# A fixed two-unit round as TensorE's order in attention, and a quantiser comparison moved three score tiles back

## The edit

Tables and rules for TensorE's order are replaced by two strings. `OPENING` lists the order up to the sixteenth step of the shifted products; `ROUND` is then repeated and covers two units: 16 tiles (T), 8 shifted products (S), 8 near parts (N), 4 value steps (V), 2 maxima (M) and 2 group sums (Q). A letter whose work is all done is skipped. Banks of the three-bank rotation follow the new order. On VectorE the comparison of a quantised chunk no longer follows its scale directly: three score tiles' maxima stand between them.

```diff
-FILL_TILES = range(UNIT, 4 * UNIT)
-FILL_STEPS = 6
-LAST_MAX_STEP = 56
-LAG = 6
-MAX_AT = (0, 3, 3, 3) + (4,) * (NP - 4)
-
-AHEAD = ((0, 13), (4, 25), (8, 34), (12, 42), (32, 84), (T * NP, 148))
+OPENING = ("vTTTvTvTTvTTFpMppTFTFpTFpTFpTF"
+           "STFNTFTFSTFTFNTFMSTFNTFTFSTFTFNTF"
+           "STFQNTFMSTFNTTSTNVTSTNVTQSTMNVTSTNVTSTNTSTNTQSTNTMSTNTSTNVTSTNVT")
+
+ROUND = "STNVTTMSNQSTTNVTSNTTSNTSMNTSTQVNTTSTNVTT"
+
+OVER_AFTER = 3
...
-SUM_AT = {(3 + b, 2): b for b in range(STEPS)}
...
+def tensor_order():
+
+    order, done = [], {letter: 0 for letter in "TSNVMQFvp"}
+
+    def last(letter):
+        return {"T": NP * UNIT, "S": T * NP, "N": T * NP, "V": NG * T, "M": NP, "Q": STEPS}.get(letter, NP * UNIT)
+
+    def place_in_order(letter):
+        n = done[letter]
+        if n == last(letter) or letter == "M" and done["T"] < UNIT * (n + 1):
+            return
+        done[letter] += 1
+        order.append({"T": ("tile", n // UNIT, n % UNIT), "S": ("shifted", n // T, n % T), "N": ("near", n // T, n % T),
+                      "V": ("values", n // T, n % T), "M": ("max", n, 0), "Q": ("sum", n, 0), "F": ("fill", n, 0),
+                      "v": ("project_v", n, 0), "p": ("project_qk", 1 + n // C, n % C)}[letter])
+
+    for letter in OPENING:
+        place_in_order(letter)
+    while done["N"] < T * NP:
+        for letter in ROUND:
+            place_in_order(letter)
+    while done["V"] < NG * T:
+        place_in_order("V")
+    return order
+
+
+TENSOR_ORDER = tensor_order()
+TURNS = [turn for turn in TENSOR_ORDER if turn[0] in ("tile", "max", "sum")]
 TURN_OF = {turn: n for n, turn in enumerate(TURNS)}
+TILES_AHEAD = {b: sum(turn[0] == "tile" for turn in TURNS[:TURN_OF["sum", b, 0]]) for b in range(STEPS)}
+
+SUM_AT = {divmod(n, UNIT): b for b, n in TILES_AHEAD.items()}
+
+OVER_AT = {divmod(n + OVER_AFTER, UNIT): b for b, n in TILES_AHEAD.items()}
...
                 if (u, i) in SUM_AT:
                     quantise["scales"](dve, SUM_AT[u, i], bank_of("sum", SUM_AT[u, i], 0))
-                    quantise["over_half"](dve, SUM_AT[u, i])
+                if (u, i) in OVER_AT:
+                    quantise["over_half"](dve, OVER_AT[u, i])
```

More of the change, by code:

```diff
@@ L62 @@
 MASKS = 4
-MAX_AT = (0, 3, 3, 3) + (4,) * (NP - 4)
-AHEAD = ((0, 13), (4, 25), (8, 34), (12, 42), (32, 84), (T * NP, 148))
-MAGS_AT = {(2 + b, 3): b for b in range(STEPS)}
-SUM_AT = {(3 + b, 2): b for b in range(STEPS)}
[L72 to L86, removed]
@@ L89 @@
-TURNS = rotation()
+OPENING = ("vTTTvTvTTvTTFpMppTFTFpTFpTFpTF"
[3 more added lines that the diff above has]
+OVER_AFTER = 3
+RAW_AFTER = {n: n for n in range(RAWS)}
+MAGS_AT = {(2 + b, 3): b for b in range(STEPS)}
+def tensor_order():
[18 more added lines that the diff above has]
+    return order
@@ L151 @@
-TENSOR_ORDER = tensor_order()
 class Chain:
```

## The program it belongs to

```python
x = x + _L0_attn_ref(_layernorm(x), wq, wk, wv, wo, rel_pos)   # x: (8, 512, 256)
x = x + _L0_ffn_ref(_layernorm(x), w_gate_up, w_proj)

def _L0_attn_ref(hidden_states, wq, wk, wv, wo, rel_pos):      # 32 heads of 8
    scores = jnp.einsum('bhqd,bhkd->bhqk', q, k) / scale
    scores = scores + _rel_bias(rel_pos, S)[None, None]
    attn = jax.nn.softmax(scores, axis=-1)
    ctx = jnp.einsum('bhqk,bhkd->bhqd', attn, v)
    return ctx.transpose(0, 2, 1, 3).reshape(B, S, HIDDEN) @ wo.T

def ternary_quant(w_fp32, g=64):                               # for w_gate_up and w_proj
    w = w_fp32.astype(jnp.bfloat16)
    w_g = w.reshape(-1, g)
    scale = jnp.clip(jnp.mean(jnp.abs(w_g), axis=-1, keepdims=True), 1e-08, None)
    q = jnp.clip(jnp.round(w_g / scale), -1, 1)
    return (q * scale).reshape(w.shape)                        # value of the straight-through form
```

## Baseline

| | us |
|---|---|
| time, median of 3 runs | 212.0 (211.72 to 212.66) |
| profiled execution, its time | 212.4 |
| its span, slowest core (core 3) | 210.7 |
| spans of the 8 cores | 202.9 to 210.7 |
| TensorE matmul busy | 188.2 (89%) |
| VectorE busy | 149.1 (71%) |
| ScalarE busy | 109.5 (52%) |
| GpSimd busy | 106.5 (51%) |
| chain that ended last | TensorE 61%, VectorE 27%, issue 4%, ScalarE 3% |

### One profiled run, no edit

One profiled execution on the slowest core, in us unless ns is written; L12 is line 12 of the kernel. 1 busy time (PEld: TensorE's weight loads), 2 busy tenths in 40 slices (PEclk: granted clock), 3 DMA queues, 4 the chain that ended last, 5 costly groups with the idle time before them and its releaser, 6 DMA issues.

```text
span 210.7 us, 3962 instructions; the slowest of 8 cores (202.9 to 210.7 us)
## 1 busy us (share of the span) xinstructions
PE 188.2 (89%) x1387; PEld 80.1 (38%) x1387; DVE 149.1 (71%) x392; ACT 109.5 (52%) x173; POOL 106.5 (51%) x175
## 2 busy tenths in 40 slices
PE   4989589998898997998998988999998887999993
PEld 2734234332232222222222322222222265888882
DVE  2759926999888889889579888667950889423321
ACT  3134112557668558747277668536877634453340
POOL 5613623353769869948826866681900012343441
PEclk9999958999999999998599999589999999999999
DMA  5664337058541561510401211001002000000101
GB/s 133 184 132 107 96 96 216 18 131 266 182 100 53 153 193 47 175 65 9 132 3 50 90 53 50 29 2 51 26 7 77 0 0 0 3 0 0 53 2 50
DMA packets 9309, 15.99 MB, mean 76 GB/s; under 512 B 1568, under 2 KB 5961, under 8 KB 9289
## 3 DMA queue, kind: packets, MB, share of 16 engines
q1 hardware_dynamic: 7913, 12.03, 18.7%
q0 software_dynamic: 944, 3.41, 6.0%
q10 hardware_dynamic: 432, 0.30, 0.5%
HBM read 10.85 MB, written 3.93 MB: 70 GB/s over the span
## 4 chain that ended last, share of the span: by engine, by line
PE 61%; DVE 27%; issue 4%; ACT 3%; POOL 2%; DMA 1%; POOLq 0%; DVEq 0%; ACTq 0%
DVE ps L807 13%; PE ps L943 12%; PE ps L894 11%; PE ps L913 8%; PE ps L1251 7%; PE ps L1264 6%; DVE w_over L323 5%; PE ps L922 5%; PE ps L679 3%; DVE w_scale L318 3%; PE ps L654 2%; DVE row_max L807 2%; ACT probs L847 1%; DMA rel_sb<-in_rel_x 1%; PE ps L934 1%
## 5 line engine op out<-in xcount | busy, mean ns | idle before, releaser
L807 DVE CUSTOM_DVE_ANT_0 ps<-ps,toep 128x512 f32<-128x512 f32 x128 | 85.8, 711 | 18.3 <-PE ps L894 17.6
L847 ACT ACTIVATE probs<-ps 128x1024 f32<-128x1024 f32 x64 | 65.3, 1023 | 44.2 <-PE ps L922 43.8
L894 PE MATMUL ps<-k_op,q_op 72*128 72x512 bf16 x120 | 48.4, 406 | 7.1 <-DVE row_max L807 7.0
L913 PE MATMUL ps<-q_op,k_op 123*128 123x512 bf16 x128 | 40.4, 398 | 0.4 <-ACT probs L847 0.4
L943 PE MATMUL ps<-probs,v_st 128*16 128x512 f32 x256 | 35.5, 622 | 0.6 <-ACT probs L847 0.6
L894 PEld LDWEIGHTS ps<-k_op,q_op 72*128 72x128 bf16 x120 | 11.7, 99 | 47.4 <-DVE row_max L807 28.0
L770 POOL CAST max_parts<-row_max 128x8 bf16<-128x8 f32 x16 | 3.5, 216 | 36.8 <-DVE row_max L807 36.8
L922 PE MATMUL ps<-near_t,hot 96*32 96x160 bf16 (+2 forms) x512 | 21.1, 238 | 0.0
L807 DVE DVE_READ_ACCUMULATOR2_ANT row_max<- 128x1 f32 x128 | 17.8, 139 | 0.0
L1123 DVE TENSOR_TENSOR probs<-probs,ps 128x256 f32<-128x256 f32 x16 | 6.7, 420 | 15.3 <-PE ps L1251 12.1
L922 PEld LDWEIGHTS ps<-near_t,hot 96*32 96x32 bf16 x512 | 7.9, 95 | 25.3 <-issue 25.3
(11 more groups left out here) (125 smaller groups left out, 242.8 us busy)
## 6 DMA issues: line engine op xcount, KB each, us to landing
q_op<-parts_scr SPq DMA_DIRECT2D x8, 288.0 KB
k_op<-parts_scr SPq DMA_DIRECT2D x24, 96.0 KB
w_raw<-in_w_gu POOLq DMA_DIRECT2D x4, 512.0 KB, 6.1
ctx_scr<-ctx_sb SPq DMA_DIRECT2D x7, 256.0 KB, 2.0
parts_scr<-split SPq DMA_DIRECT2D x12, 128.0 KB, 3.7
w_raw<-in_w_p POOLq DMA_DIRECT2D x2, 512.0 KB, 6.4
wqk<-in_wqk_t SPq DMA_DIRECT2D x2, 384.0 KB, 6.9
x_sb<-in_x SPq DMA_DIRECT2D x2, 256.0 KB, 3.9
```

Of the source, the lines that this page charges most:

```text
L807: nc.vector.tensor_tensor_reduce(out=ps[:, bank, :], in0=ps[:, bank, :], in1=toep[:, P * qt:P * qt + S][:, ::-1], scale=1.0, scalar=-3.0e3 ...
L847: nc.scalar.activation(probs[:, T * pair + kt], ps[:, bank:bank + 2, :], ACT.Exp).then_inc(exp_done, 1)
L894: nc.tensor.matmul(ps[:, bank_of("tile", u, i), :], q_op[0:QK_ROWS, head, P * qt:P * qt + P], k_op[0:QK_ROWS, head, :], start=True, stop=T ...
L913: last = nc.tensor.matmul(ps[:, shift_bank(u, kt) + s, :], k_op[0:ALL_ROWS, head, P * kt:P * kt + P], q_op[0:ALL_ROWS, head, :], start=Tru ...
```

## On the chip

Faster: a run takes 6.0% less time than it did.

The time fell from 212.33 to 199.97 us (medians of 4 runs each; ratio 0.9401, 95% interval 0.9359 to 0.9444). The forecast of 208.0 us and its range of 203.5 to 212.5 both lie above it.

A forecast was written before the change was run, and what follows sets the result against it. The prediction took neither TensorE nor VectorE as sole bound, but their coupling through three score banks. 0.35 us per unit times twelve gives 4 us; 212.0 less 4 is 208.0 us, range 203.5 to 212.5.

The forecast's parts named there:

- Step 1: Between 50 and 150 us TensorE and VectorE wait for each other through three score banks, losing about 1 us per unit.
- Step 2: Of the lost 1 us per unit, 0.35 us comes back over twelve units: 4 us, nearly all on the path.
- Step 3: In attention, splitting scale from comparison and spreading score tiles more evenly between context matmuls bring the gain; no separate sizes.
- Step 4: The longest hold of VectorE, by scale and comparison together, falls from about 1.5 to 1.0 us.
- Step 5: The opening stays nearly the old one; no size given.
- Step 6: What follows 165 us is untouched by the change.
- Step 7: The clock spreads the result: a denser stream may shift slow stretches either way by one of about 4 us.
- The way to a slower result: ScalarE work and the second maxima transpose delay shifted products: 0.2 us per unit plus one slow-clock stretch, 216 us; slower 0.15.

## Afterwards

### Why the change gave three times what was forecast

**The main cause.** TensorE no longer waits for VectorE: the new order puts the tiles where the long value steps are, and the comparison stands apart from its scale. On cores at full clock, TensorE stood idle for 11.4 us between the first exponential and the last value product before and for 0.7 us after; two units of attention take 13.97 us instead of 16.03, and the whole stretch 111.3 instead of 124.0 us. In 50 to 150 us of the slowest core TensorE's 7.0 us of matmul waits for row maxima are gone, and VectorE's waits for tiles fell from 15.1 to 4.9 us. One effect is added to it and one is taken off: the waits had also let TensorE's clock fall, 4 to 5 us on the slowest core; and on the fast cores 3.7 us come back as a longer wait between the last value product and the first gate product.

**Step 1, the coupling of the two engines through three score banks: right.** The forecast read both engines as nearly full and waiting for each other, and put the loss at about 1 us per unit. The loss was there, and nearly all of it was to be had: (16.03 − 13.97) / 2 = 1.03 us per unit.

**Step 2, how much comes back: wrong, and this is the step that failed.** The forecast counted 0.35 us per unit, 4 us in all. That fraction rested on no row; 1.03 us per unit came back. A bound would have served. VectorE's own work, eight maxima at 0.64 us, a scale of 0.69 and a comparison of 0.82 to 0.99, is 6.6 to 6.8 us per unit. TensorE's is the larger: before the change it was busy for 35.83 of 40 us in 90 to 130 us of the fast core, 7.2 us of the 8.0 of each unit, which leaves, as an estimate, 0.8 us per unit or some 10 us to gain. After the change it is busy for all 40.00 us, and a unit takes 6.99; VectorE is busy for 38.21 and still waits now and then. So it is TensorE's own work that ends the gain now.

**Step 3, what does it.** The forecast named the split of scale and comparison, and the tiles spread between the value matmuls, without a share for each. With the order alone two units take 14.32 us, with the comparison moved alone 15.27. So the order carries 1.7 of 2.06 us in steady state. Old and new order have the same matmuls; in the old one four steps in a row hold a value product of 0.86 us and four hold none, with two tiles in each. VectorE runs dry behind the value products: between 98 and 115 us of the fast core before, its four waits for tiles (0.55 to 0.68 us) all stand there and none in the steps without values. TensorE's two waits (0.53 and 0.68 us) follow the two pairs of scale and comparison. That the banks also fill by themselves in the steps without values was not shown. The round puts three tiles into each step with values and none to two into the others, and sets one of the four value steps apart. Two tiles in each step again cost 0.70 us per two units; that one value step put back beside its neighbours, and so away from its three tiles, cost 0.34; the comparison put back behind the scale cost 0.35. Of the remaining 0.7 us (places of maxima and sums, and how the parts act together) no run took a share apart.

**Step 4, the comparison's length.** The forecast took the longest hold of VectorE by scale and comparison as about 1.5 us, falling to 1.0. On the fast core the median comparison was 1.304 us before, a hold of 2.0 us with its scale, and is 0.688 after, because in the round it falls where no long GpSimd operation is running (that of 96.94 us ends at 98.10, the comparison starts at 98.82). Cut to 64 columns in the old order, it took 0.95 us where a GpSimd operation of 1.15 us had begun 0.28 us ahead of it, and 0.27 us where that operation was at its end; both ended 0.08 us behind it. So the excess over 0.69 us was a wait. By the Trainium skill, page "SBUF — State Buffer", section "SBUF: two separate sides", VectorE with two inputs in SBUF and GpSimd share a port pair that is "an exclusive lock, not a bandwidth split", and the second one waits for the whole instruction; the 0.27 and 0.95 us agree. Moving the comparison by itself in the old order did not bring it to a free place in every unit (1.42 us at 105.46).

**Step 5, the opening nearly unchanged: the order is, the time is not.** The first eight exponentials take 17.0 instead of 17.9 us, and they do so with the comparison moved alone, not with the order alone.

**Step 6, nothing changes behind 165 us: wrong in one place.** What follows the first gate matmul takes 33.9 us before and 34.0 after. But the wait between the last value product and the first gate product is 13.5 instead of 9.8 us. Three things stand in it. The round completes the context of the seventh group one step later in the sequence; its copy stood 9.5 us ahead of the end of the last value matmul and stands 7.7 us ahead of it now. Its store is followed by the reload after 3.6 us instead of 2.0. On each core a packet of 16 KB of the instruction queue now runs among the store's packets, where none did before; that it is the cause was not tried apart. The division by the sums, which had begun 3.3 us ahead of the end of the values, now begins 0.3 us behind it, and the output projection starts 5.1 instead of 2.8 us after them. And in this longer wait TensorE's clock falls, on all eight cores: the first half of the projection takes 3.40 us instead of 1.97. With one value step of the round put one step earlier the copy stands 9.0 us ahead, the store takes 2.0 us, no clock falls there, and the wait is 9.8 us again. The program takes 198.9 us then although two units cost 0.34 us more, which is no clear gain over the 200.0 us of the change (197.4 to 200.2 against 198.9 to 200.3).

**Step 7, the clock: wrong as chance, and the amount came near by luck.** The forecast let a slow stretch of about 4 us come or go. That price fits half of the 7.8 us between the slowest core, which had two such stretches, and the fastest, which had none; but 2.8 us of these lie ahead of the first exponential, and both stretches together cost 4.9 us of attention (128.9 against 124.0). They are a consequence of what the change removes. In the old kernel one core's TensorE was busy 1.09 of 2 us where it waited for VectorE, and then ran at 1.2 GHz for 7 us. With products of zeros added to just those waits, and the schedule otherwise the same, the clock stayed at full speed on all cores between 50 and 150 us, in both profiled executions. With one such product in each of two steps the slowest core took 206.5 instead of 210.7 us, and the kernel 208.2 instead of 212.5, with more work on TensorE; one of seven executions of the old kernel beside it took 208.7 as well, with no core's mean clock below 0.973. A wait makes the fall possible and does not decide it: behind the same 1.20 us of waiting the clock of five cores fell and that of three did not, and in two variants of the new round one of eight cores still had a slow stretch before 90 us. Which condition decides was not tried. By the Trainium skill, page "TensorE: Matmul & The Clock Gate", section "A second HAM failure mode: psum-queue depth-cycling", short idle times of TensorE while it goes through PSUM banks make its clock swing between half and full; the traces here agree (0.51 and 0.50 behind the waits, 1.00 once they were filled).

Each half of the change alone gives 9.4 and 9.7 us, both together only 12.4. Each half alone ends the slow stretches, and these 4 to 5 us are counted once; the schedules overlap too, since on the fast cores the halves give 5.7 and 5.6 us and both together 9.0.

**The way to a slower result** that the forecast named, ScalarE and the second maxima transpose holding back the shifted products, stayed small: on the fastest core, between 50 and 130 us, the largest wait of TensorE's weight loads for exponentials is 1.7 us in 4 waits, and the wait for the maxima's DMA is 0.5 us, once.

**The sum, for the slowest core:** 210.7 − 197.2 = 13.5 us. Its first exponential starts at 38.0 and at 37.9 us and what follows the first gate product takes 34.0 us in both. Attention takes 128.9 and 111.1 us, 17.8 less: 12.7 as on the cores at full clock, and 4.9 for the slow clock, which leaves 0.2. The wait behind it takes 9.8 and 14.2 us, 4.4 more.

### What to carry to other kernels

Where two engines hand tiles over through a few banks, compare the rates step by step, not over the whole stretch: give the long steps of the producer more tiles and the short ones fewer, and place long operations of the consumer singly. Take the work per round of each engine at full clock, and the largest of these as the bound of the gain; price a fraction of it only where a row names what will still wait. When an order changes, follow the last product of each group through its copy and DMA to the stage behind, since a shorter stretch in front can lay that way bare.

### What the runs showed of the hardware that was not expected

- TensorE's clock fell to 1.2 GHz for 3 to 7 us at a time in the middle of a stream in which the engine was 93% busy and no wait of its matmuls was longer than 1.20 us. With one added product of zeros in each of two steps per chunk it stayed at 2.4 GHz between 50 and 150 us on all eight cores, at no loss on the fastest core (202.2 against 202.9 us). With two products per step the fastest core took 204.7 us, and the second product gained nothing. A half-speed stretch in the output projection made its first eight matmuls take 3.40 us instead of 1.97.
- A comparison of 64 columns took 0.95 us where a GpSimd operation had just begun and 0.27 where one was at its end, and ended 0.08 us behind it both times: what it starts behind on GpSimd matters more than its size. GpSimd waits in turn: its first cast of the maxima took 0.53 us against 0.19 where it began beside a comparison of the new round.
- The same store of a context was followed by its reload after 2.03 us in one kernel and after 3.62 in another with nearly the same order, and it kept to one side or the other on all eight cores (2.0 to 2.1, 3.1 to 4.2). Wherever it was long, a packet of 16 KB of the instruction queue (1.0 to 1.8 us) ran among its packets, and where it was short none did; no run tried this apart.
